# Context keys and values of the second attention: computed in the first attention's stage and kept in DRAM

### What does this kernel compute?

```python
x = x + _L0_xattn_ref(_layernorm(x), ctx_512, ...)   # 16 heads of 8; context raw, keys and values from Wkv
x = x + _L0_ffn_ref(_layernorm(x), ...)              # one of 8 experts a token
x = x + _L1_xattn_ref(_layernorm(x), ctx_512, ...)   # attention a1 on itself, then a2 on the context
x = x + _L1_ffn_ref(_layernorm(x), ...)              # four of 64 experts a token

def _mha(x, y, wq, wk, wv, ...):                     # 16 heads of 32; in a2, y is the context
    yn = _ln(y, lny_g, lny_b)
    k = einsum('btc,hcd->bhtd', yn, wk)
    v = einsum('btc,hcd->bhtd', yn, wv)
    ...
```

### Which lines change?

The first attention's step now also normalises the context of its batch (statistics on VectorE, root and normalisation on GpSimd, into a second half of each context row), transposes raw and normalised context together, and projects the second attention's context keys and values from it. ScalarE copies both into a buffer, and one DMA for each batch stores them to DRAM (`kv_d`, 128 rows of 992 floats). The weights have 128 rows, with zeros where the other half of the context stands. In the double attention a DMA loads keys and values back into their tiles, and TensorE's and ScalarE's work for them is gone. The score rows of the first attention are made for four row groups in turn; some of its small results move from one PSUM bank to another; and the fills of `c_d` with zeros are issued in the double attention's stage.

```diff
+    kv_d = nc.dram_tensor("kv_d", (NB * P, KV), F32).ap()
...
-        wkvT0 = sb("wkvT0", [LAT, 2 * P])
+        wkvT0 = sb("wkvT0", [P, 2 * P])
...
                 if u and u.batch == 0:
                     load_rest()
                     start_lists()
-                if u and u.batch >= 2:
-                    sp.wait_ge(s_zT, u.n(1, 0))
+                if u:
+                    sp.wait_ge(s_v2, u.n(1, 1))
                     sp.nop(nofuse=True)
-                if u:
-                    sp.dma_start(c_rows[u.batch], zeros4).then_inc(s_c0, 16)
+                    sp.dma_start(kv_d[bass.ds(u.batch * P, P), :], kv[:, u.bs, :]).then_inc(s_kvst[u.bs], 16)
...
+            for s in range(2):
+                sp.wait_ge(s_kvst[s], 16 * (NB // 2))
...
+                    sp.dma_start(c_rows[y.batch], zeros4).then_inc(s_c0, 16)
+                if h and h.a:
+
+                    sp.wait_ge(s_scoreT, h.l(1, -1))
+                    sp.nop(nofuse=True)
+                    sp.dma_start(kT2[:, h.slot, 0:4 * CTX], kv_d[bass.ds(h.batch * P, P), 0:4 * CTX])\
+                        .then_inc(s_kvld[h.bs], 16)
...
+                    sp.wait_ge(s_val, h.l(1, -1))
+                    sp.nop(nofuse=True)
+                    sp.dma_start(vS[0:CTX, h.slot, :], kv_d[bass.ds(h.batch * P, CTX), 4 * CTX:KV])\
+                        .then_inc(s_kvld[h.bs], 16)
...
-                for k in range(2):
-                    if positive(n := u.n(2, k - 1)):
-                        pe.wait_ge(s_aexp, n)
-                        pe.nop(nofuse=True)
-                    for q in range(2):
-                        for g in (2 * k, 2 * k + 1):
-                            r = slice(32 * g, 32 * g + 32)
-                            last = mm(core[:, g, q * w:(q + 1) * w], qT[r, s, q * P:(q + 1) * P],
-                                      kT2[r, s, q * w:(q + 1) * w], start=True, stop=True)
-                    last.then_inc(s_ascore, 1)
+                if positive(n := u.n(2, 0)):
+                    pe.wait_ge(s_aexp, n)
+                    pe.nop(nofuse=True)
+                for q in range(2):
+                    for g in range(NG):
+                        r = slice(32 * g, 32 * g + 32)
+                        last = mm(core[:, g, q * w:(q + 1) * w], qT[r, s, q * P:(q + 1) * P],
+                                  kT2[r, s, q * w:(q + 1) * w], start=True, stop=True)
+                        if q == 1 and g % 2 == 1:
+                            last.then_inc(s_ascore, 1)
...
                     tr(m0[:, 0:P], zS[:, :], ident)
-                    tr(m0[0:LAT, P:P + CTX], ctx_sb[:, h.batch, :], ident[0:CTX, 0:CTX]).then_inc(s_ht, 1)
+                    pe.wait_ge(s_cn, h.n(1, 1))
+                    tr(m0[:, P:P + CTX], ctx_sb[:, h.batch, :], ident[0:CTX, 0:CTX]).then_inc(s_ht, 1)
...
+                    if u:
+                        pe.wait_ge(s_v2, u.n(1, 1))
+                    for c in range(4):
+                        last = mm(dbank[:, c * CTX:(c + 1) * CTX], wk[1][:, c * P:(c + 1) * P], cT[:, :],
+                                  start=True, stop=True)
+                    last.then_inc(s_k2ps, 1)
...
+                if t2:
+                    pe.wait_ge(s_oT, t2.n(1, 1))
                 if t:
                     denominators_a(t)
                 if u:
                     pe.wait_ge(s_anm, u.n(1, 1))
-                    if t2:
-                        pe.wait_ge(s_oT, t2.n(1, 1))
                     tr(obank[:, 0:P], nma[:, 0:P], ident)
                     tr(obank[:, P:2 * P], nma[:, 16:P + 16], ident).then_inc(s_anmt, 1)
                 if t2:
-                    pe.wait_ge(s_oT, t2.n(1, 1))
                     if t3:
                         pe.wait_ge(s_xnT, t3.n(1, 1))
                     mm(m0[:, 0:P], oT[:, t2.slot, 0:P], woT0[:, :], start=True, stop=True)\
                         .then_inc(s_li1, 1)
                 if u:
                     score_columns_a(u)
+                if h:
+                    pe.wait_ge(s_k2, h.n(1, 1))
+                    mm(dbank[0:CTX, :], cT[:, :], wv[1][:, :], start=True, stop=True).then_inc(s_v2ps, 1)
                 if t:
-                    values_a(t)
-                if t and (t3 or t4):
                     pe.wait_ge(s_adenT, t.n(1, 1))
                 if t3:
                     pe.wait_ge(s_xnT, t3.n(1, 1))
-                    router_logits(t3, dbank, wrT0, E0)
+                    router_logits(t3, obank, wrT0, E0)
                 if t4:
-                    router_counts(t4, dbank[:, P:2 * P], E0)
+                    router_counts(t4, obank[:, E0:3 * E0], E0)
+                if t:
+                    values_a(t)
...
-                pe.wait_ge(s_k, u.n(1, 1))
+                if u.a:
+                    pe.wait_ge(s_kvld[u.bs], u.pair(32) + 32)
+                else:
+                    pe.wait_ge(s_k, u.gb(1, 1))
...
+                    if u and not u.a:
+                        pe.wait_ge(s_v, u.gb(1, 1))
+                    if t2:
+                        pe.wait_ge(s_denT, t2.l(1, 1))
                     denominators(t)
...
-                    if h.a:
-                        pe.wait_ge(s_c, 1)
                     pe.wait_ge(s_z, h.n(1, 1))
-                    last = tr(m0[:, 0:P], zS[:, :], ident)
-                    if h.a:
-                        last = tr(m0[0:LAT, P:P + CTX], ctx_sb[:, h.batch, :], ident[0:CTX, 0:CTX])
-                    last.then_inc(s_ht, 1)
+                    tr(m0[:, 0:P], zS[:, :], ident).then_inc(s_ht, 1)
...
-                if h:
+                if h and not h.a:
                     if t:
                         pe.wait_ge(s_denT, t.l(1, 1))
-                    project(h, dbank, wk[h.a][0:h.rk, :], y[:, :], h.T, s_kps)
+                    project(h, dbank, wk[0], yT[:, :], TOK, s_kps)
...
-                if h:
-                    pe.wait_ge(s_k, h.n(1, 1))
-                    mm(dbank[0:h.T, :], y[:, :], wv[h.a][0:h.rk, :], start=True, stop=True)\
+                if h and not h.a:
+                    pe.wait_ge(s_k, h.gb(1, 1))
+                    mm(dbank[:, :], yT[:, :], wv[0][:, :], start=True, stop=True)\
                         .then_inc(s_vps, 1)
...
+                    if u:
+                        act.wait_ge(s_v2ps, u.n(1, 1))
+                    af(cT[:, :], m0[:, P:P + CTX], ACT.Identity, bias=cols[:, 1, 3:4], scale=cols[:, 1, 2:3])
                     af(zT[:, :], m0[:, 0:P], ACT.Copy).then_inc(s_zT, 1)
+                if u:
+                    act.wait_ge(s_v2ps, u.n(1, 1))
+                    af(kv[0:CTX, u.bs, 4 * CTX:KV], dbank[0:CTX, :], ACT.Copy).then_inc(s_v2, 1)
...
+                    act.wait_ge(s_k2ps, h.n(1, 1))
+                    if positive(n := h.pair(16)):
+                        act.wait_ge(s_kvst[h.bs], n)
+                    af(kv[:, h.bs, 0:4 * CTX], dbank[:, 0:4 * CTX], ACT.Copy).then_inc(s_k2, 1)
...
-                if positive(n := h.l(1, 0)):
-                    act.wait_ge(s_vps, n)
-                if h.a:
-                    af(cT[:, :], m0[0:LAT, P:P + CTX], ACT.Identity,
-                       bias=cols[0:LAT, 1, 3:4], scale=cols[0:LAT, 1, 2:3])
-                else:
+                if not h.a:
+                    if positive(n := h.b(1, 0)):
+                        act.wait_ge(s_vps, n)
                     af(yT[:, :], m0[:, 0:P], ACT.Identity, bias=cols[:, 0, 3:4], scale=cols[:, 0, 2:3])
...
-                if h:
-                    act.wait_ge(s_kps, h.l(1, 1))
-                    af(kT2[:, h.slot, 0:4 * h.T], dbank[:, 0:4 * h.T], ACT.Copy).then_inc(s_k, 1)
+                if h and not h.a:
+                    act.wait_ge(s_kps, h.b(1, 1))
+                    af(kT2[:, h.slot, :], dbank[:, :], ACT.Copy).then_inc(s_k, 1)
...
-                if h:
-                    act.wait_ge(s_vps, h.l(1, 1))
+                if h and not h.a:
+                    act.wait_ge(s_vps, h.b(1, 1))
                     if positive(n := h.l(1, -1)):
                         act.wait_ge(s_val, n)
-                    af(vS[0:h.T, h.slot, :], dbank[0:h.T, :], ACT.Copy).then_inc(s_v, 1)
+                    af(vS[:, h.slot, :], dbank[:, :], ACT.Copy).then_inc(s_v, 1)
...
-                    rstd(st_h, s_hadd, h2.n(1, 1)).then_inc(s_hrstd, 1)
+                    g_.tensor_scalar(st_hc[:, :, 8], st_hc[:, :, 7], 1.0, EPS, ALU.mult, ALU.add)\
+                        .then_inc(s_hadd, 1)
+                    pool.wait_ge(s_hadd, h2.n(1, 1))
+                    pool.nop(nofuse=True)
+                    g_.tensor_tensor(st_hc[:, :, 9], st_hc[:, :, 8], neghalf.to_broadcast([P, 2]), ALU.pow)\
+                        .then_inc(s_hrstd, 1)
+                    pool.wait_ge(s_hrstd, h2.n(1, 1))
+                    pool.nop(nofuse=True)
+                    normalise(ctx_sb[:, h2.batch, LAT:2 * LAT], ctx_sb[:, h2.batch, 0:LAT], st_c, CTX)\
+                        .then_inc(s_cn, 1)
...
```

(135 more changed lines are left out.)

14 lines of the change are left out of this document (1 added, 13 removed).

### What does the profiler show before the change?

One profiled execution on the slowest core, in us unless ns is written; L12 is line 12 of the kernel. 1 busy time (PEld: TensorE's weight loads), 2 busy tenths in 40 slices (PEclk: granted clock), 3 DMA queues, 4 the chain that ended last, 5 costly groups with the idle time before them and its releaser, 6 DMA issues. The chain is left out here.

```text
span 2463.6 us, 92470 instructions
## 1 busy us (share of the span) xinstructions
PE 2215.4 (90%) x34600; PEld 1834.5 (74%) x34600; DVE 1767.3 (72%) x6038; ACT 1633.3 (66%) x3410; POOL 1538.9 (62%) x2510
## 2 busy tenths in 40 slices
PE   6999899985986999999999999999999999985555
PEld 4777677764885788888888888888888888873433
DVE  4777678764673677777778777777787778764568
ACT  4556556642553688888888888888888888873210
POOL 1545455552453567777777777777777777764556
PEclk9999999997997999999999999999999999995975
DMA  7243623212220011100000000000000000000248
GB/s 151 70 87 75 64 72 80 54 28 53 62 56 9 5 33 64 49 13 12 8 10 8 8 7 6 8 7 7 6 7 6 7 5 7 4 3 18 70 146 240
DMA packets 147879, 99.91 MB, mean 41 GB/s; under 512 B 47690, under 2 KB 129646, under 8 KB 147054
## 3 DMA queue, kind: packets, MB, share of 16 engines
q1 hardware_dynamic: 130798, 78.24, 13.6%
q0 software_dynamic: 16640, 15.76, 2.2%
HBM read 51.59 MB, written 56.80 MB: 44 GB/s over the span
## 5 line engine op out<-in xcount | busy, mean ns | idle before, releaser
L1739 DVE TENSOR_REDUCE rdx<-core 128x16 f32<-128x1920 f32 (+1 forms) x128 | 284.7, 2224 | 154.3 <-PE core L811 154.0
L1274 POOL DMA_INDIRECT xs_d<-xpay,dest x256 | 268.2, 1048 | 187.3 <-DVE st_x L1643 106.0
L1113 ACT ACTIVATE kbd<-core 128x1024 f32<-128x1024 f32 (+1 forms) x256 | 245.8, 1011 | 8.2 <-PE core L850 8.2
L811 PEld LDWEIGHTS core<-pTm,qT 32*128 32x128 f32 x4096 | 125.8, 186 | 98.1 <-ACT qT L1117 94.3
L845 PE MATMUL core<-qT,pTm 32*128 32x128 f32 (+1 forms) x4096 | 194.6, 306 | 0.4 <-ACT nm3T L1099 0.4
L1176 POOL TENSOR_SCALAR st_h<-st_h 128x1 f32<-128x1 f32 x192 | 45.3, 236 | 220.2 <-DVE st_h L1373 163.9
L845 PEld LDWEIGHTS core<-qT,pTm 32*128 32x128 f32 (+1 forms) x4096 | 162.0, 186 | 19.3 <-issue 10.9
L1130 ACT ACT_TABLE_LOAD x128 | 164.2, 1283 | 2.3
L1108 ACT ACT_TABLE_LOAD x124 | 159.1, 1283 | 2.2
L1428 DVE TENSOR_REDUCE rdx<-core 128x8 f32<-128x960 f32 x128 | 142.2, 1152 | 23.2 <-PE core L646 22.7
L797 PE MATMUL bank<-zT,wq 128*128 128x128 f32 x1024 | 150.0, 290 | 0.5 <-DVE oT L1666 0.5
(11 more groups left out here) (247 smaller groups left out, 6954.1 us busy)
## 6 DMA issues: line engine op xcount, KB each, us to landing
c_d<-zeros SPq DMA_DIRECT2D x64, 256.0 KB
big<-c_d SPq DMA_DIRECT2D x64, 256.0 KB
big<-in_w SPq DMA_DIRECT2D x3, 2048.0 KB, 8.5
qT<-xs_d SPq DMA_DIRECT2D x72, 64.0 KB
vS<-xs_d SPq DMA_DIRECT2D x64, 65.0 KB, 1.9
xs_d<-zeros SPq DMA_DIRECT2D x8, 512.0 KB
yb<-y_d SPq DMA_DIRECT2D x64, 64.0 KB
xs_d<-xpay,dest POOLq DMA_INDIRECT x256, 2.3
```

What stands on the lines that cost most here:

```text
L811: last = mm(core[:, g, c * T:(c + 1) * T], qT[r, s, c * P:(c + 1) * P], kT2[r, s, c * T:(c + 1) * T], start=True, stop=True)
L1113: af(pTb[0:u.T, 2 * k:2 * k + 2, :], core[0:u.T, 2 * k:2 * k + 2, :], ACT.Exp, scale=SCALE).then_inc(s_pexp, 1)
L1274: g_.indirect_dma_start(out=xs1_d, out_offset=bass.IndirectOffsetOnAxis(ap=dest[:, v.bs, k:k + 1], axis=0), in_=xpay[:, v.bs, k, :], in_of ...
L1739: v_.tensor_reduce(nm_part[0], core[:, :, 0:4 * T].rearrange("p g (c t) -> p g c t", c=4), AX.X, ALU.max, negate=True).then_inc(s_part, 1)
```

### What were the times without the change?

| | before |
|---|---|
| time, median of 3 | 2464.14 us |
| profiled execution, span | 2463.6 us |
| TensorE busy over the span | 2215.4 us (90%) |
| VectorE, ScalarE, GpSimd busy | 1767.3, 1633.3, 1538.9 us |
| first attention, 200 to 400 us | TensorE busy 183.15, VectorE 151.82, ScalarE 116.89, GpSimd 106.72 of 200 us; granted clock 0.96; DMA share 0.43 |
| first experts, 600 to 700 us | TensorE busy 87.83, VectorE 63.01 of 100 us; granted clock 0.97 |
| double attention, 1500 to 2100 us | TensorE busy 598.07, VectorE 465.96, ScalarE 504.61, GpSimd 447.51 of 600 us; granted clock 1.00; DMA share 0.03 |

### Did it help?

The edit cost 1.2% of the run time.

The changed kernel takes 2485.22 us (median of 6 runs, 2483.49 to 2497.11) against 2463.72 us (6 runs, 2457.6 to 2467.18) for the kernel before: a ratio of 1.0118, 95% interval 1.009 to 1.0146. It is slower by some 21 us. The profiled execution of the changed kernel is the longest of its six, 2497.11 us with a span of 2495.4 us, so about 12 us of its difference from the profile before are not part of the result.

The account below looks back on a forecast made before the run. TensorE was taken to bound both attention stages; -103 (double attention) + 109 (first attention) - 25 (idle time, clock) - 10 (experts) + 3 (start) = -26 us, giving 2432 us, between 2370 and 2485.

Parts of the forecast that it names:

- TensorE bounds both stages: Both attention stages: TensorE busy nearly all the time in the double attention, 92% of it in the first.
- What TensorE could give: Double attention: removing the second attention's context products and transpose saves 1.6 us per batch, 103 us over 64.
- the key products' 1.15 us: Double attention: removed key products had covered the way of the negated maxima, so about 0.5 of 1.15 us is gained.
- nothing for the transpose: Double attention: the context transpose, 0.27 us, falls where TensorE already waits at times for the maxima; counted as nothing.
- +109 us of TensorE work: First attention: added key and value products, less what the score rows return, cost 109 us over 64 batches.
- 25 us for idle time and clock: First attention: about 25 us off, as TensorE's idle time is filled and its granted clock, 0.96, may rise.
- the products cost: First attention: the second attention's context key and value products add 1.15 + 1.12 = 2.3 us per batch.
- the score rows gave back: First attention: score rows made by four row groups instead of two, from 1.65 us; some 0.55 us comes back.
- Their net of 1.7 us: First attention: added products less the score rows' return, 1.7 us per batch, 109 us over 64.
- The stretch with the routing and the first experts: Expert stage: loses VectorE's context work, about -10 us.
- The start: Start of the kernel: loads more, +3 us.
- The strongest way to the other side: Both attentions: first pays the full 109 us, second returns only 1.0 us per batch, 64 us; ends at 2500 us.

### Why was the prediction wrong?

The forecast was 2432 us, 26 us faster by its sum; measured were 2485.22 us, 1.2% slower.

**The main cause.** The change took the second attention's context products off TensorE in the double attention, but there GpSimd's round was as long as TensorE's work within some 0.1 us (in each pair of steps 20.3 us of instructions on end and one wait of 1.85 us for VectorE, which itself waits for GpSimd, beside the 22.3 us that a pair took), so almost nothing was won, while the same products cost their time in the first attention. The double attention became 13.5 us shorter (1450.6 to 1437.1 us), the first attention 54.3 us longer (517.7 to 572.0 us). That GpSimd holds the stage was shown twice. With GpSimd's causal masks left out of the changed kernel it took 2389.76 us, and the stage 1347.8 us, 89 us less; the same masks left out of the kernel before gave 3.6 us in the stage. With the slot numbers of the expert picks computed earlier on VectorE, so that GpSimd no longer waits 1.85 us in each pair of steps, the changed kernel took 2415.89 us, and the stage 1370.9 us, 66 us less.

**The step that failed.** "TensorE bounds both stages", read from its busy share, 598.07 of 600 us. It was true, and it was not enough: the sum took what TensorE gives up for what the stage gives up. A second engine stood level with it. GpSimd was busy 447.51 of 600 us, 75%, the least of the four, and looked like slack. It was not: in its timeline one wait stood out in a pair of some 22 us, 1.85 us for VectorE, and otherwise there were mostly the gaps of 0.15 to 0.5 us between small instructions, which no busy share counts. The timeline of the kernel before has the wait ahead of a scatter:

```profile
1491.67 1.06 POOL L1274 DMA_INDIRECT xs_d<-xpay,dest  x1 [1.85 <-DVE st_x L1643]
```

and its page had the sum of such waits, 187.3 us of idle time ahead of the scatters, 106.0 us of it ended by VectorE:

```profile
L1274 POOL DMA_INDIRECT xs_d<-xpay,dest x256 | 268.2, 1048 | 187.3 <-DVE st_x L1643 106.0
```

The Trainium skill, in "Perfetto Trace Analysis", section "Identifying the Most-Contended Engine", takes the engine with the highest occupancy for the one to improve, calls occupancy a fair measure for GpSimd, and for TensorE asks for the busy share of its weight loads instead of its matmuls. By that rule the changed kernel's double attention would be TensorE's, with weight loads busy for 475.12 of 600 us (matmuls 553.39), and GpSimd, at 451.59, the last of the four to look at. This case does not agree: one call moved in VectorE's program, which shortened GpSimd's wait, took 66 us from the stage. The same page's section "Optimization Strategy" asks for the gaps on the engine and for what ends them. With this the trace agrees: the gap of 1.85 us, ended by VectorE, was the one to close.

**What TensorE could give.** The forecast said 1.6 us a batch, 103 us: of the key products' 1.15 us about 0.5, all of the value product, nothing for the transpose. This was about right as the size of TensorE's own saving, though the 0.5 us was read from a step in which self-attention keys are projected, whose products stay; in the step where the products went away the way of the maxima shortened from 1.50 to 0.91 us. When GpSimd was relieved of the masks, the stage stood at 1347.8 us, 102.8 us under the kernel before, with TensorE at 97%; 3.6 us of that the masks give without the change. In the steady part a pair fell from 22.31 to 20.68 us, 1.6 us. With nothing left out, and the slot numbers moved, the stage stood 79.7 us under the kernel before.

**The first attention.** Forecast was +109 us of TensorE work, less 25 us for idle time and clock, +84 us in all; measured were +54 us in the profiled runs. The four traces with the new first attention have 559, 572, 565 and 557 us between the first and the last score rows, in the mean 563 us, and the two with the old one 518 and 503 us, in the mean 510.5 us: +53 us. The single terms were right: the products cost 1.06 and 1.15 us a batch (forecast 2.3 us for both), and the score rows gave back 0.5 us (forecast 0.55 us). Their net of 1.7 us as TensorE's added time was nearly twice too large. TensorE's busy time from 200 to 520 us went from 295.53 us for 40 batches to 298.94 us for 36, that is from 7.39 to 8.30 us, +0.9 us a batch and not +1.7. Two reasons can be read from the rows; neither was tested by a run of its own. The busy times of groups of overlapping matmuls add up to more than the engine's own (368.3 us beside 295.53 us before, 379.3 us beside 298.94 us after), so a group's time overstates what it adds. And summed in that way the groups rise from 9.2 to 10.5 us a batch, by 1.3 and not 1.7 us: other products became cheaper, among them the router's (0.39 to 0.29 us a batch) and the first attention's keys (0.49 to 0.39 us). The 25 us for filled gaps and a higher clock did not come: TensorE stood idle for 24.5 us in 40 batches before and 21.1 us in 36 after, 0.6 us a batch both times, and its granted clock there went from 0.97 to 0.98.

**Smaller terms.** The stretch with the routing and the first experts became 22.8 us shorter (forecast 10 us). VectorE's context work is out of it, but no run took that stretch apart. The start cost 6.5 us (forecast 3 us).

**The strongest way to the other side** was named as the first attention paying 109 us in full and the second giving back 64 us, for 2500 us. The side was right and the mechanism was not: the first attention paid half of that, and the second gave back 13.5 us.

### What carries over to other kernels?

A full engine is a bound, not the only one: before work is taken off it, look at the timeline of each other engine over one period and count time from the first to the last instruction of its queue, gaps between dependent instructions included, and with them each wait for an engine that is itself waiting for this one (here 20.3 and 1.85 us). What is left of the period, and not the busy share, is about the most that the change can give by itself: here 22.3 us a pair before, less 22.2, and 0.1 us a pair was gained.

Where a quiet engine stands for long in one place each period, see what it waits for and what stands ahead of that in the other engine's queue. Here two small instructions behind an unrelated wait cost 66 us, and moving them cost nothing.

### What did the runs show of the hardware?

A pair of GpSimd instructions on 128x1 values costs some 0.9 us of its queue: 0.19 us for the first, about 0.15 us between them, 0.57 us for the root. There are seven of these in a pair of steps, some 6.3 us, nearly three times what both masks of 128x1024 take (1.09 and 1.13 us). A scatter holds GpSimd for 0.97 to 1.10 us, in most cases with 0.3 to 0.5 us idle ahead of it, and one started 0.94 us after the instruction that made its slot numbers had ended (1520.30 to 1521.24), where a small instruction follows its producer by 0.1 to 0.2 us.

In the double attention, traffic to memory of 40 GB/s in place of 6 left no wait that ends on a DMA in the trace from 1500 to 2100 us; with the zero fills of `c_d` moved back to the first attention it was 29 GB/s, and the stage took 1436.9 us for 1437.1. What the loads of keys and values cost by themselves was not tested.
